# Packing the small early inputs of a fused transformer kernel, and moving its first weight preparation

### What does this kernel compute?

```python
h0 = concat(einsum(patchify(x), tok_W) + tok_b, txt_W[x_txt] + pe)   # (16, 548, 64)
h = layernorm(h0) * norm_g + norm_b
Q, K, V = h @ wq + bq, h @ wk + bk, h @ wv + bv
R = h0_normed_input + relu(Q @ K.T * D**-0.5) @ V
h1 = layernorm(R + relu(R @ w1 + b1) @ w2 + b2) * fnorm_g + fnorm_b
...
```

### What was edited?

Twenty-four small inputs are laid side by side on the host into three inputs: `pack_first` (identity, patch bias, positions), `pack_attn` (norm, Q, K and V weights and biases) and `pack_ffn` (the rest of the early ones). Each is one DMA, each has its own semaphore, and the tiles become views of them. The token ids move from GpSimd's queue to the head of ScalarE's; `tok_w` goes from ScalarE's to the head of SyncE's, followed by `pack_attn` and `pack_first`; `pack_ffn` follows the patches on ScalarE's. TensorE's three bias products move ahead of the patch matmuls. `prep` moves ahead of `norm1a` of sample 0 (nominal time 39.1 to 10), two copies of it become a stage `tables` at 60, and the wait for the image tokens moves from the head of VectorE's stages to the image tile of the norm's statistics.

```diff
+PACKS = dict(
+    pack_first=dict(ident=(P, P), tok_b=(P, 1), pe=(P, TXT, D)),
+    pack_attn=dict(norm_b=(D, 1), norm_g=(P, 1), wq=(P, 4 * D), wk=(P, 4 * D), wv=(P, 2 * D), bq=(P, 1), bk=(P, 1), bv=(P, D)),
+    pack_ffn=dict(w1=(P, 2 * F_ATTN), b1=(P, 1), w2=(P, D), b2=(P, 1), fg=(P, D), fb=(P, D), gw=(P, 2 * E), gb=(P, E),
+                  tri=(P, P), order=(P, GMAX * SLOTS, E), base=(P, E), limit=(P, E)),
+)
...
-        DVE_ONCE = ((39.1, "prep", 0), (176.25, "late_weights", 0), (715.75, "moe_gains", 0), (762.5, "low_moe", 0))
+        DVE_ONCE = ((10, "prep", 0), (60, "tables", 0), (176.25, "late_weights", 0), (715.75, "moe_gains", 0), (762.5, "low_moe", 0))
...
         @block.sync
         def _(sp):
-            for n in ("ident", "tok_b"):
-                sp.dma_start(w[n][:], i[n]).then_inc(sem("patches_in"), 16)
-            for n in EARLY[:EARLY_BY_SP]:
-                sp.dma_start(w[n][:], i[n]).then_inc(sem("early_in"), 16)
-            sp.wait_ge(sem("patches_in"), 48)
+            sp.dma_start(w["tok_w"][:], i["tok_w"]).then_inc(sem("tok_w_in"), 16)
+            for n in ("pack_attn", "pack_first"):
+                sp.dma_start(w[n][:], i[n]).then_inc(sem(n), 16)
             for q in range(PATCH_LOADS):
                 sp.wait_ge(sem(f"patches_in{q}"), 16)
-            sp.wait_ge(sem("early_in"), EARLY_IN)
+            for n in PACKS:
+                sp.wait_ge(sem(n), 16)
             sp.dma_start(fw1, i["fw1"]).then_inc(sem("middle_in"), 16)
...
         @block.gpsimd
         def _(pool):
-            pool.dma_start(w["ids"][:], i["ids"]).then_inc(sem("ids_in"), 16)
             pool.wait_ge(sem("ids_in"), 16)
...
             pe.wait_ge(sem("zero_set"), 1)
-            pe.wait_ge(sem("patches_in"), 48)
+            pe.wait_ge(sem("pack_attn"), 16)
+            pe.matmul(bank(7)[:, 0:1], w["wq"][0:D, 0:P], w["norm_b"][:], start=True, stop=True)
+            pe.matmul(bank(7)[:, 1:2], w["wk"][0:D, 0:P], w["norm_b"][:], start=True, stop=True)
+            pe.matmul(bank(7)[:, 64:64 + D], w["norm_b"][:].to_broadcast([D, P]), w["wv"][0:D, 0:D], start=True, stop=True).then_inc(sem("bias_prod"), 1)
+            pe.wait_ge(sem("tok_w_in"), 16)
             for k in range(KC):
...
+            pe.wait_ge(sem("pack_first"), 16)
             for h in range(2):
                 pe.wait_ge(sem("img_t"), h + 1)
...
-            pe.wait_ge(sem("early_in"), EARLY_IN)
-            pe.matmul(bank(7)[:, 0:1], w["wq"][0:D, 0:P], w["norm_b"][:], start=True, stop=True)
...
         @block.scalar
         def _(act):
-            act.dma_start(w["tok_w"][:], i["tok_w"]).then_inc(sem("patches_in"), 16)
+            act.dma_start(w["ids"][:], i["ids"]).then_inc(sem("ids_in"), 16)
             for q in range(PATCH_LOADS):
                 part_k = slice(q * KC // PATCH_LOADS, (q + 1) * KC // PATCH_LOADS)
                 act.dma_start(patches[:, part_k, :], i["patches"][:, part_k, :]).then_inc(sem(f"patches_in{q}"), 16)
-            for n in EARLY[EARLY_BY_SP:]:
-                act.dma_start(w[n][:], i[n]).then_inc(sem("early_in"), 16)
+            act.dma_start(w["pack_ffn"][:], i["pack_ffn"]).then_inc(sem("pack_ffn"), 16)
...
-        def norm_stats(dve, st, src, mv):
+        def norm_stats(dve, st, src, mv, image=None, images=0):
             for s in range(SLOTS):
+                if s == IMG and image is not None:
+                    dve.wait_ge(image, images)
                 st(dve.bn_stats(stats[:, s, :], src[:, s, :]))
...
-            dve.wait_ge(sem("early_in"), EARLY_IN)
-            dve.wait_ge(sem("img_h"), 1)
-
-            def prep(_):
+            def tables(_):
+                dve.wait_ge(sem("pack_ffn"), 16)
                 step_of(dve.tensor_copy(tri_b[:], w["tri"][:]))
                 step_of(dve.tensor_copy(carry[:], w["base"][:]))
+                sync()
+
+            def prep(_):
+                dve.wait_ge(sem("pack_attn"), 16)
                 dve.wait_ge(sem("bias_prod"), 1)
```

More of the change, by code:

```diff
@@ L1 @@
+import math
 from contextlib import ExitStack
@@ L173, in early_fusion_kernel @@
                 w[name] = sb("w_" + name, list(i[name].shape), i[name].dtype)
+        for pack, parts in PACKS.items():
+            at = 0
+            for name, shape in parts.items():
+                cols = math.prod(shape[1:])
+                w[name] = w[pack][0:shape[0], at:at + cols]
+                if len(shape) == 3:
+                    w[name] = w[name].rearrange("p (a c) -> p a c", a=shape[1])
+                at += cols
         ident = w["ident"]
@@ L407, in early_fusion_kernel @@
         block = ctx.enter_context(nc.Block())
-        EARLY = [n for n in ("pe", "norm_b", "norm_g", "wq", "wk", "wv", "bq", "bk", "bv", "w1", "b1", "w2", "b2", "fg", "fb", "gw", "gb", "tri", "order", "base", "limit")]
         MIDDLE = ["fln_b", "fln_g", "fb1", "wkv", "kv_b", "ak", "vg", "vb", "diag", "heads"]
-        LATE = [n for n in w if n not in EARLY + MIDDLE + ["ids", "tok_w", "tok_b", "ident"]]
-        EARLY_BY_SP = 12
-        EARLY_IN, MIDDLE_IN, LATE_IN = 16 * len(EARLY), 16 * (len(MIDDLE) + 1), 16 * (len(LATE) + 1)
+        PACKED = [n for parts in PACKS.values() for n in parts]
+        LATE = [n for n in w if n not in MIDDLE + PACKED + list(PACKS) + ["ids", "tok_w"]]
+        MIDDLE_IN, LATE_IN = 16 * (len(MIDDLE) + 1), 16 * (len(LATE) + 1)
         B_STEPS = [(e, c, t) for c, t in ((0, 3), (3, 2), (5, 4), (9, 2)) for e in range(E)]
@@ L1162, in offset @@
                 if b == 0:
-                    pool.wait_ge(sem("prep"), 1)
+                    pool.wait_ge(sem("pack_ffn"), 16)
                 pool.wait_ge(sem("norm1b"), (b + 1) * PER["norm1b"])
@@ L1242, in _ @@
                 last.then_inc(sem("img_turn"), 1)
-            pe.wait_ge(sem("early_in"), EARLY_IN)
-            pe.matmul(bank(7)[:, 0:1], w["wq"][0:D, 0:P], w["norm_b"][:], start=True, stop=True)
-            pe.matmul(bank(7)[:, 1:2], w["wk"][0:D, 0:P], w["norm_b"][:], start=True, stop=True)
-            pe.matmul(bank(7)[:, 64:64 + D], w["norm_b"][:].to_broadcast([D, P]), w["wv"][0:D, 0:D], start=True, stop=True).then_inc(sem("bias_prod"), 1)
             pe.wait_ge(sem("prep"), 1)
@@ L1325, in ffn1 @@
             def ffn1(b):
+                if b == 0:
+                    pe.wait_ge(sem("pack_ffn"), 16)
                 banks.take(pe, WIDE, sem("ff"), b + 1)
@@ L1433, in _ @@
                 act.dma_start(patches[:, part_k, :], i["patches"][:, part_k, :]).then_inc(sem(f"patches_in{q}"), 16)
-            for n in EARLY[EARLY_BY_SP:]:
-                act.dma_start(w[n][:], i[n]).then_inc(sem("early_in"), 16)
+            act.dma_start(w["pack_ffn"][:], i["pack_ffn"]).then_inc(sem("pack_ffn"), 16)
             act.wait_ge(sem("zero_set"), 1)
             act.activation(sd3[0][:, 0:1], eps_t[:, 0:1], ACT.Sqrt)
-            act.wait_ge(sem("patches_in"), 48)
+            act.wait_ge(sem("pack_first"), 16)
             for h in range(2):
@@ L1670, in norm1a @@
                 st = Steps(dve, sem("norm1a"), "norm1a", b)
-                if b == 8:
-                    dve.wait_ge(sem("img_h"), 2)
+                if b == 0:
+                    dve.wait_ge(sem("pack_first"), 16)
                 shared.take(dve, ("stats",), sem("norm1a"), (b + 1) * PER["norm1a"])
@@ L1680, in norm1a @@
                 st.sync()
-                norm_stats(dve, st, H[:, b], mv1[b % 2])
+                norm_stats(dve, st, H[:, b], mv1[b % 2], sem("img_h") if b % 8 == 0 else None, b // 8 + 1)
                 st.close()
@@ L1829, in _ @@
             table = dict(resid=resid, q_low=q_low, norm1a=norm1a, norm2a=norm2a, gate=gate, norm3b=norm3b, k_low=k_low, vals=vals, norm1b=norm1b, norm2b=norm2b,
-                         place=place, norm3a=norm3a, prep=prep, late_weights=late_weights, moe_gains=moe_gains, low_moe=low_moe)
+                         place=place, norm3a=norm3a, prep=prep, tables=tables, late_weights=late_weights, moe_gains=moe_gains, low_moe=low_moe)
             for name, b in in_order(DVE_ONE, DVE_MOVED, DVE_ONCE):
@@ L1928, in host_inputs @@
     )
+    for pack, parts in PACKS.items():
+        cols = []
+        for name, shape in parts.items():
+            flat = np.asarray(h.pop(name), np.float32).reshape(shape[0], -1)
+            cols.append(np.concatenate([flat, np.zeros((P - shape[0], flat.shape[1]), np.float32)]))
+        h[pack] = np.concatenate(cols, 1)
     return {n: np.ascontiguousarray(v) for n, v in h.items()}
```

### What does the profiler show before the change?

One profiled execution on the slowest core, in us unless ns is written; L12 is line 12 of the kernel. 1 busy time (PEld: TensorE's weight loads), 2 busy tenths in 40 slices (PEclk: granted clock), 3 DMA queues, 4 the chain that ended last, 5 costly groups with the idle time before them and its releaser, 6 DMA issues. The chain is left out here.

```text
span 794.2 us, 15813 instructions
## 1 busy us (share of the span) xinstructions
PE 710.0 (89%) x4619; PEld 481.1 (61%) x4619; DVE 615.5 (77%) x2308; ACT 452.0 (57%) x956; POOL 436.3 (55%) x470
## 2 busy tenths in 40 slices
PE   3699999998997799995689999999999999999994
PEld 1477776676764457663346666666666666666672
DVE  4568989999889546577789998999999899775421
ACT  2266656565552056660356776666777666677552
POOL 4654327776566700236757877777787774323321
PEclk9599999999999799996599999999999999999998
DMA  7930000000000013321032122333321222333020
GB/s 215 331 120 14 11 12 19 20 22 11 4 5 4 5 40 88 96 76 25 7 63 61 35 44 57 66 66 67 66 54 24 64 60 65 66 66 65 14 60 14
DMA packets 60976, 43.69 MB, mean 55 GB/s; under 512 B 29100, under 2 KB 56252, under 8 KB 60636
## 3 DMA queue, kind: packets, MB, share of 16 engines
q1 hardware_dynamic: 51820, 36.35, 18.3%
q0 software_dynamic: 7200, 4.17, 2.6%
q10 hardware_dynamic: 1872, 2.18, 0.9%
HBM read 31.66 MB, written 13.47 MB: 57 GB/s over the span
## 5 line engine op out<-in xcount | busy, mean ns | idle before, releaser
L787 ACT ACTIVATE scratch<-psum,fb 128x512 f32<-128x512 f32 (+2 forms) x288 | 171.9, 666 | 55.4 <-PE psum L1213 41.5
L700 PE MATMUL psum<-scratch,w_fw 128*64 128x256 f32 (+2 forms) x1152 | 136.5, 376 | 1.6 <-DVE prob L1050 0.8
L569 POOL DMA_INDIRECT uu<-expert_out,slot_i x80 | 85.7, 1071 | 89.8 <-DMA expert_out<-X 69.4
L610 POOL TENSOR_TENSOR prob<-prob,scratch 128x256 f32<-128x256 f32 (+2 forms) x126 | 80.8, 642 | 94.2 <-DVE scratch L1050 91.0
L1151 POOL DMA_INDIRECT slots_buf<-xt,slot_i x80 | 81.5, 1018 | 50.5 <-issue 32.5
L700 PEld LDWEIGHTS psum<-scratch,w_fw 128*64 128x64 f32 x1152 | 78.6, 136 | 41.6 <-issue 11.4
L1137 POOL DMA_INDIRECT emb<-in_table,w_ids x64 | 63.3, 989 | 58.7 <-DVE stats L1579 36.0
L1212 PE MATMUL psum<-kh,fw_hi 128*128 128x512 f32 x176 | 77.4, 440 | 3.7 <-ACT scratch L787 3.7
L1477 ACT ACTIVATE prob<-psum 128x292 f32<-128x292 f32 (+1 forms) x160 | 55.2, 397 | 40.8 <-PE psum L1279 40.5
L1050 DVE SCALAR_TENSOR_TENSOR scratch<-psum,w_fb,X 128x256 f32<-128x256 f32 (+1 forms) x119 | 53.8, 459 | 25.6 <-PE psum L700 25.1
L1213 PE MATMUL psum<-kh,fw_lo 128*128 128x512 f32 x176 | 69.5, 395 | 0.0
(11 more groups left out here) (272 smaller groups left out, 1642.3 us busy)
## 6 DMA issues: line engine op xcount, KB each, us to landing
X<-share_buf SPq DMA_DIRECT2D x32, 512.0 KB
slots_buf<-zeros SPq DMA_DIRECT2D x8, 352.0 KB, 5.4
expert_out<-zeros SPq DMA_DIRECT2D x8, 352.0 KB, 4.3
out<-H SPq DMA_DIRECT2D x16, 128.0 KB
X<-in_patches ACTq DMA_DIRECT2D x3, 576.0 KB, 8.0
slots_buf<-xt,slot_i POOLq DMA_INDIRECT x80, 2.2
uu<-expert_out,slot_i POOLq DMA_INDIRECT x80, 2.5
emb<-in_table,w_ids POOLq DMA_INDIRECT x64, 2.5
```

The costliest lines, as they stand in the source:

```text
L569: pool.indirect_dma_start(yg[b % 2][0:rows, s, :], None, expert_out, bass.IndirectOffsetOnAxis(slot_i[0:rows, b, (s + 1) % SLOTS:(s + 1) % ...
L610: pool.tensor_tensor(total[t % 2][:, 0:z], total[t % 2][:, 0:z], part[m % PARTS][:, 0:z], ALU.add).then_inc(sem("summed"), 1)
L700: last = pe.matmul(bank(6 + n % 2)[h * D:(h + 1) * D, 0:z], w["fw2"][:, e * J + j, :], hid[(J * n + j) % (J * UNITS)][:, h * z:(h + 1) * z ...
L787: act.activation(hid[m % (J * UNITS)][:, 0:z], bank(2 + m % 4)[:, 0:z], ACT.Gelu, bias=fb1[:, e * J + j:e * J + j + 1]).then_inc(sem("gelu ...
```

### How long did it take before?

| | before |
|---|---|
| median of three runs | 791.94 us (790.62 to 796.68) |
| the profiled execution's own time | 796.31 us |
| its span, first to last instruction | 794.2 us |
| TensorE busy (matmul) | 710.0 us, 89% |
| VectorE busy | 615.5 us, 77% |
| ScalarE busy | 452.0 us, 57% |
| GpSimd busy | 436.3 us, 55% |
| mean granted TensorE clock | 0.950 of full speed |

### What was expected?

The prediction took the first 20 us to be bound by the first sample's wait for loads; the transpose at 17.2 and not 20.08 saves 2.9 us, 791.94 - 2.9 = 789.0 us, range 785.5 to 792.3 for 8 in 10.

### Faster or slower?

New time over old: 0.9953, so close to no change.

| | before | after |
|---|---|---|
| median of 22 runs each, run side by side | 795.54 us (790.62 to 799.64) | 791.51 us (786.75 to 795.83) |
| ratio of the times, 95% interval | | 0.9953 [0.9937, 0.9969] |
| second comparison (23 and 12 runs) | 795.49 us | 791.88 us, 0.9956 [0.9925, 0.9987] |
| first traced execution: time, span | 796.31, 794.2 us | 789.72, 787.2 us |
| second traced execution: span | 792.6 us | 793.5 us |

The ratio stands for 795.54 x 0.0047 = 3.7 us (2.5 to 5.0). The last two rows are a warning: one pair of spans says 7.0 us faster, the other 0.9 us slower. Runs of one kernel spread over 9 us, so times are taken from the medians. Traces are read mainly for starts in the first 50 us, and where both traces of a kernel exist, for both.

The account below looks back on a forecast made before the run.

Parts of the forecast that it names:

- The arrival of the inputs: First sample: ids land at 3 to 4 us, gathers done by about 11, image half at 14.6, first transpose at 17.2.
- The preparation: Weight preparation ahead of the first norm's reciprocal on VectorE: its about 1.4 us falls into idle time.
- What reaches the end: Time saved ahead of the first transpose, 2.9 us, reaches the end nearly whole, as TensorE is full from 60 us.
- The clock at the start: Granted clock of 0.50 at 32 to 36 us: an earlier start may move that stretch a few us either way.
- The way to the other side: Pack of about 350 KB ahead of the patch matmuls lands after 11 us, images come later: about 795 us.

### Why was the prediction right, and the step that was too narrow?

**The main cause of the outcome.** The kernel is 3.7 us faster (ratio 0.9953) mainly because the token ids land 5 us sooner (the gathers begin at 3.42 in both traces, and at 8.88 and 8.23 before), so that the gathered rows of the first and above all of the second sample no longer hold up VectorE; TensorE's first K product, which comes behind both, starts 3.9 us sooner (mean of two traces each). Moving the ids alone brought 2.4 us of the 3.7 (ratio 0.9970, interval 0.9949 to 0.9991). Holding back the second sample's gathers, with every other part of the change in place, turned the gain into a loss of 5.1 us (1.0064), though the first sample's transpose still started about 2 us sooner than before.

**The forecast.** It was 2.9 us saved (ratio 0.9963), 789.0 us in 785.5 to 792.3, no change over 1%. Measured: 3.7 us, 791.51 us. The level was set by the first three runs of the kernel before (791.94); over 22 runs its median was 795.54, so the ratio is the fair comparison, and the forecast lies in its interval.

**The arrival of the inputs: held.** Forecast: ids at 3 to 4 us, text ready by about 11, image half at 14.6, transpose at 17.2. Traced twice: gathers from 3.42; text at 11.33 and 11.35; the image tile's statistic at 14.41 and 15.21; transpose at 16.90 and 17.70. The 3 to 4 us had no row of the kernel before behind them. That the image tile would come last was right: VectorE waited 2.01 and 2.79 us for it.

**The preparation: right in direction, small.** The forecast let its 1.4 us fall into idle time and counted that in the 2.9 us. Put back alone it cost 0.5 us between aggregation and reciprocal, as the square roots overlap it anyway, and 0.7 us in the time, which the intervals don't tell from none.

**What reaches the end: the step that missed.** The forecast said that the time saved ahead of the first transpose reaches the end nearly whole, "and nothing more". The first transpose is not the gate. TensorE's order puts the second sample's transposes ahead of the first K product, and before, the second sample's rows arrived last (VectorE waited 2.40 and 2.14 us for them, until 22.73 and 21.81). With the ids moved alone, the first transpose started at 19.68, as before (19.75, mean of two traces), and the kernel still gained 2.4 us; VectorE's correction of the third sample's Q, near 45 us, came 2.3 us sooner. In the changed kernel the first transpose starts 2.4 us sooner (mean of two traces each: 17.30 against 19.75), the first K product 3.9 us and that correction 4.7 us. So the sum used the wrong start, and that its 2.9 us came near the measured 3.7 us was luck.

**The 4.7 us are not carried whole either.** They stand unchanged from the third to the eighth sample (near 110 us). Then a part is lost where TensorE's clock falls. In the four traces that lead (the changed kernel twice, the preparation put back, the ids moved alone) the mean granted clock at 190 to 200 us is 0.83; in the four that don't (the kernel before twice, the late ids, the second sample held) it is 1.00. From VectorE's 14th to its 15th correction of Q the former take 10.2 to 10.7 us, the latter 9.4. Further behind, the four leading traces have another half-speed stretch and the others don't: at 402 to 440 us the mean granted clock is 0.91 (changed, both), 0.96 (preparation put back) and 0.96 (ids moved alone), and 1.00 in the other four, and from VectorE's first pair of copies into `emb` to its fourth they take 66.5 to 66.8 us against 63.9 to 64.1. In the changed kernel that is 1.0 us and 2.7 us given back. The longer intervals and the half-speed stretches come together in all eight traces; that the one causes the other is read from this and was not tested. Between and behind these places the leads move in either direction, so the ends of single traces say little, and no run shows how the 3.7 us of the medians are made up behind 110 us. The forecast had none of this.

**The clock at the start: its direction was left open, and it helped little.** The first half-speed stretch follows TensorE's work: it ended at 38.8 and 36.4 us before and at 31.2 and 32.8 us after. Between the first K product (3.9 us sooner, mean of two traces each) and VectorE's correction of the third sample's Q (4.7 us sooner) the lead grew by 0.8 us, so what the clock gave up to there is under 1 us.

**The way to the other side: its bound was not reached, but a part of it is there.** The forecast named the pack of about 350 KB ahead of the patch matmuls as the danger, were it to land after 11 us. It landed by 6.50 and 6.47. The three bias products now run first, and the patch matmuls began at 7.94 and 7.91, where before they began at 7.62 and 6.32; they ended at 12.40 and 13.20 against 12.75 and 10.98, 0.9 us later on the mean. As the image tile is the first sample's last input, that is a cost of the change. With the ids back on GpSimd's queue the pack came at 8.61 and the patch matmuls began at 10.05.

**Open.** How much the packs bring by themselves was not measured, as no kernel had them alone. (The three packs hold 3, 8 and 12 small inputs, 23 and not twenty-four.) The leads at the third correction of Q show only that the parts do not add: packs and early preparation with late ids lead by -0.1 us, early ids alone by 2.3, all together by 4.7, and without the preparation's move by 4.3. With the ids moved alone the first add waited until 15.40 for a small weight; with the packs it ran at 11.33. That, and the rest of the gain beyond 2.4 us, fits the packs with their own semaphores, but is argued, not shown. With late ids the time was 1.8 us shorter with an interval that holds zero, which its start does not explain. Why the kernels with an early start get the two further half-speed stretches is open as well. The later one in the second trace of the changed kernel:

```profile
403.00:420.00 17.00, 15.37 (x79) 10.66 (x78) 12.36 (x48) 9.64 (x19) 3.58 (x5) 0.80 0.32 68
```

The same stretch in the first trace of the kernel before:

```profile
403.00:420.00 17.00, 13.67 (x82) 8.68 (x81) 15.58 (x63) 9.39 (x19) 6.15 (x7) 1.00 0.36 71
```

### What carries over to other kernels?

When engines run a fixed interleaved order, read a start-up saving at the last stage in that order that still waits for an input, here the first sample's K product behind the second sample's rows, and not at the first stage. Then follow it further: here over 3 us were given back at two later places where the clock fell. The load that begins the longest serial chain (ids, then eight gathers 1.25 us apart) belongs at the head of a queue, ahead of the bulk. One pair of traces can be off by more than the effect: two executions of the same kernel were 2.15 us apart at 27 us, and of two pairs of spans one said 7.0 us faster and the other 0.9 us slower, where the ratio of the medians says 3.7 us.

### What did the runs show of the hardware?

**A small load behind bulk.** The 32 KB of ids took 7.3 and 6.7 us from issue to landing on GpSimd's queue in the kernel before, 6.5 us there in the changed one, and at the head of ScalarE's queue 2.0 us in one trace and 2.4 us in the four others. In the kernel before the ids were issued at 1.27 us, behind the patch weights (0.73) and the start of the patches (1,728 KB, from 1.15); at the head of ScalarE's queue they were issued at 0.72, ahead of both. Whether the queue or the place in time did it was not separated. The Trainium skill, "DMA: Bandwidth & Descriptors", Specifications, gives about 1 us against 0.6 us to the first byte for the GpSimd path and the sync/scalar path. An estimate from that page is 0.4 us for the path; the 4 to 5 us seen here are far more, so by that rule the path explains little of it. The traffic may explain the rest, but no run here isolates it.

**VectorE and GpSimd in each other's way.** The second sample's product into `X` took 1.72 us in the first trace of the kernel before and 0.48 in the second. In the first, GpSimd's add overlapped it, in the second it came behind. Timeline of both engines in the first trace of the kernel before:

```profile
26.13 1.72 DVE L1695 TENSOR_TENSOR X<-zt,rs 128x320 f32<-128x320 f32 x1
26.62 0.87 POOL L1165 TENSOR_TENSOR H<-H,w_fb 128x320 f32<-128x320 f32 x1
```

And in its second trace:

```profile
25.21 0.48 DVE L1695 TENSOR_TENSOR X<-zt,rs 128x320 f32<-128x320 f32 x1
...
26.23 0.86 POOL L1165 TENSOR_TENSOR H<-H,w_fb 128x320 f32<-128x320 f32 x1
```

The 1.24 us stand on the path to the first K product and are over half of the 2.15 us between these two executions. With the ids moved alone it took 1.72 us again. In the changed kernel two of the second sample's products overlap GpSimd's add (1.08 and 1.10 us): they take 0.97 and 1.03 us in the first trace and 0.95 and 0.92 in the second, where each takes 0.43 to 0.49 alone, so about 1 us of this cost is in it both times. The Trainium skill, "SBUF — State Buffer", SBUF: two separate sides, says that a VectorE instruction with two inputs in SBUF and a GpSimd instruction that reads SBUF exclude each other through a shared port pair. By that rule one waits for the other's whole instruction, 0.87 us here; the trace agrees in kind and shows somewhat more. By the same section the one that starts first keeps the ports; in the row VectorE's instruction starts first (26.13 against 26.62) and is still the one that takes longer, though starts and lengths on GpSimd are rough in these profiles.
